# The prelude of a hypergraph layer kernel, written out per engine

**Trace summary.** How to read it: one execution, slowest core, us unless ns; L and a number is a source line. 1 busy time by engine, 2 the same in 40 slices (tenths; PEclk the granted TensorE clock), 3 DMA queues, 4 the chain that set the end, 5 groups by cost and what they waited for, 6 DMA issues and landing times.

```text
span 350.0 us, 10490 instructions
## 1 busy us (share of the span) xinstructions
PE 331.5 (95%) x2844; PEld 328.2 (94%) x2844; DVE 328.0 (94%) x1082; ACT 247.3 (71%) x588; POOL 214.6 (61%) x268
## 2 busy tenths in 40 slices
PE   1889999999999999999999999999999999999972
PEld 1879999999999999999999999999999999999971
DVE  3899999999999999999999999999999999999984
ACT  3476677777777777777778777777777777778644
POOL 3667755566776555577755556776555677755420
PEclk9999999999999999999999999999999999999997
DMA  7732222333331232343222234331232333210002
GB/s 221 187 77 76 63 75 78 88 96 105 105 102 65 85 92 76 104 105 105 76 89 75 87 93 105 105 99 67 88 91 75 105 105 105 75 60 16 32 33 90
DMA packets 31582, 31.27 MB, mean 89 GB/s; under 512 B 17968, under 2 KB 18640, under 8 KB 31568
## 3 DMA queue, kind: packets, MB, share of 16 engines
q1 hardware_dynamic: 31568, 31.11, 31.0%
HBM read 18.78 MB, written 8.39 MB: 78 GB/s over the span
## 4 chain that ended last, share of the span: by engine, by line
PE 90%; DVE 5%; DMA 2%; issue 1%; ACT 1%; SPq 0%; ACTq 0%; DVEq 0%
PE ys L436 16%; PE zr L410 16%; PE qs L453 8%; PE ys L441 8%; PE zr L415 8%; PE ps L392 8%; PE zr L424 7%; PE aps L379 4%; PE aps L377 4%; PE qs L458 4%; PE ps L397 4%; DMA w_in<-in_L_gnn_W_dram 2%; DVE r_lo L659 1%; PE zr L472 1%; DVE w_c L554 1%
## 5 line engine op out<-in xcount | busy, mean ns | idle before, releaser
L994 POOL TENSOR_TENSOR hb_hi<-ht,edge_inv 128x512 fp32r<-128x512 f32 x32 | 33.5, 1046 | 108.7 <-DVE edge_inv L729 108.7
L881 ACT ACTIVATE r<-v 128x512 f32<-128x512 f32 x64 | 40.5, 633 | 44.3 <-DVE v L577 44.3
L410 PE MATMUL zr<-w_hi,p_hi 128*128 128x256 f32 x256 | 64.4, 276 | 0.8 <-ACT p_hi L903 0.8
L410 PE MATMUL zr<-w_lo,p_hi 128*128 128x256 f32 x256 | 64.4, 276 | 0.0
L436 PE MATMUL ys<-w_hi,r_hi 128*128 128x256 f32 x256 | 61.4, 277 | 0.5 <-ACT r_hi L886 0.5
L436 PE MATMUL ys<-w_lo,r_hi 128*128 128x256 f32 x256 | 61.2, 276 | 0.0
L987 POOL TENSOR_TENSOR y_lo<-y,y_hi 128x256 fp32r<-128x256 f32 x64 | 47.4, 759 | 11.6 <-ACT y_hi L875 11.4
L577 DVE SCALAR_TENSOR_TENSOR v<-zr,node_inv,b_all 128x512 f32<-128x512 f32 x64 | 47.7, 745 | 3.3 <-PE zr L415 1.6
L415 PE MATMUL zr<-w_hi,p_lo 128*128 128x256 f32 x256 | 50.1, 277 | 0.0
L436 PEld LDWEIGHTS ys<-w_hi,r_hi 128*128 128x128 f32 x256 | 48.2, 188 | 0.9 <-issue 0.8
L410 PEld LDWEIGHTS zr<-w_hi,p_hi 128*128 128x128 f32 x256 | 48.0, 188 | 0.9 <-issue 0.9
(11 more groups left out here) (91 smaller groups left out, 987.8 us busy)
## 6 DMA issues: line engine op xcount, KB each, us to landing
adj_in<-in_adj_dram SPq DMA_DIRECT2D x32, 256.0 KB, 2.8
x_in<-in_x_dram SPq DMA_DIRECT2D x32, 256.0 KB, 2.6
out_dram<-out_sb SPq DMA_DIRECT2D x32, 256.0 KB, 2.0
w_in<-in_L_gnn_W_dram SPq DMA_DIRECT2D x2, 512.0 KB, 6.6
h_cols<-h SPq DMA_TRANSPOSE x30, 2.9
gamma_all<-in_L_gnn_gamma_dram SPq DMA_DIRECT2D x1, 256.0 KB, 7.2
b_all<-in_L_gnn_b_dram SPq DMA_DIRECT2D x1, 256.0 KB, 8.4
beta_all<-in_L_gnn_beta_dram SPq DMA_DIRECT2D x1, 256.0 KB, 8.4
```

The costliest lines, as they stand in the source:

```text
L410: pe.matmul(z_ps[t][:, cols], p_hi[:, k, at], w[:, k, cols], start=(k == 0 and w is w1_hi), stop=False)
L881: act.activation(r[:, t, :], v[:, t, :], ACT.Relu).then_inc(r_tile, 1)
```

**Timings so far.**

| | before |
|---|---|
| time, median of 3 runs | 351.95 us (351.78 to 352.3) |
| the profiled execution's own time | 351.89 us |
| its span in the profile | 350.0 us |
| granted TensorE clock, mean | 0.995 |
| TensorE busy (matmul) | 331.5 us, 95% |
| VectorE busy | 328.0 us, 94% |
| ScalarE busy | 247.3 us, 71% |
| GpSimd busy | 214.6 us, 61% |

**Computes.**

```python
def hypergraph_conv(x, adj, W, b):
    H = (adj != 0).astype(x.dtype)
    w = adj.reshape(N, -1)[:, :C]                 # first row of adj, per graph
    xw = jnp.einsum('ncd,hd->nch', x, W)
    Dn = jnp.einsum('nce,ne->nc', H, w)
    Dn = jnp.where(Dn > 0, 1.0 / Dn, 0.0)
    Be = H.sum(axis=1)
    Be = jnp.where(Be > 0, 1.0 / Be, 0.0)
    m = Be[:, :, None] * jnp.einsum('nce,nch->neh', H, xw)
    out = Dn[:, :, None] * jnp.einsum('nce,neh->nch', H, m)
    return out + b

h = relu(hypergraph_conv(x, adj, W1, b1))
h = layer_norm(h, gamma, beta)
y = hypergraph_conv(h, adj, W2, b2) + x
out = layernorm(x + y)                            # over the last axis, no weights
```

**Modification.** The two slots of number -2 and -1 are replaced by a `prelude` that is written out for each engine, and slot 0 gets an order of its own.

- TensorE: 8 and 12 transposes of the identity into a bank that nothing reads stand around the first transposes. Graph 0's matrix is built before W1 is transposed. W2 is transposed after graph 1's matrix, not before it. The row of beta is spread by a matmul with a broadcast column, between the two halves of graph 0's `project`.
- VectorE: scales W2 by gamma and by -1/512 in one pass that also gives the sum; the two-step sums, the shift and the centring are gone. In slot 0 the statistics of graph 0's first tile stand behind the splits of graph 1's matrix, and the split of r ahead of the second tile's statistics; p's split of graph 1 comes right after the means, ahead of the rest of the statistics.
- ScalarE: makes `hb_hi` of graph 0 and `hb_lo` of graph 1, centres W2, sums W2 times beta in slot 0 and not in slot -1, copies out the row of beta, and makes `y_hi` of graph 0 ahead of `x_hi` of graph 2.
- GpSimd: waits for `hb_lo` before it makes `x_lo` of graph 0, and makes W2 times beta only when graph 2's incidence is done. It no longer scales W2 by gamma, nor repeats beta's column.
- DMA queue: b1 comes ahead of b2, and x of graph 1 ahead of beta.

```diff
@@ -278,14 +272,9 @@
             if not isinstance(value, int) or value > 0:
                 eng.wait_ge(s, value)
 
-        def run(eng, slot, setup=None, ahead=2):
-
-
-
-            slot(-1, 0)
-            if setup:
-                setup()
-            slot(-1, 1)
+        def run(eng, slot, prelude, ahead=2):
+
+            prelude()
             for m in range(2):
                 slot(m, 0)
                 slot(m, 1)
@@ -327,10 +316,10 @@
             sp.dma_start(w2_in[:, :, :], W2.rearrange("(k p) h -> p k h", p=P)).then_inc(s_w2, 16)
             sp.dma_start(gamma_all[:, :], rows(gamma)).then_inc(s_gamma, 16)
             load_adj(0, 1)
+            sp.dma_start(b1_all[:, :], rows(b1)).then_inc(s_b1, 16)
             sp.dma_start(b2_all[:, :], rows(b2)).then_inc(s_b2, 16)
-            sp.dma_start(b1_all[:, :], rows(b1)).then_inc(s_b1, 16)
+            load_x(0, 1)
             sp.dma_start(beta_all[:, :], rows(beta)).then_inc(s_beta, 16)
-            load_x(0, 1)
 
             def slot(m, j):
                 if known(m, j + 2):
@@ -349,7 +338,11 @@
                     sp.dma_start(out_rows[2 * m + (j - 2)], out_sb[j % 2][:, :, :]) \
                       .then_inc(out_stored[j % 2], 16)
 
-            run(sp, slot, ahead=4)
+            def prelude():
+                slot(-1, 0)
+                slot(-1, 1)
+
+            run(sp, slot, prelude, ahead=4)
...
@@ -459,12 +452,19 @@
                                         stop=(k == CT - 1))
                 ins.then_inc(Q_done, 1)
 
-            def setup():
+            def warm(count):
+
+                for _ in range(count):
+                    pe.transpose(warm_ps, ident[:, :], ident[:, :])
+
+            def transpose_columns():
 
                 pe.wait_ge(s_wrow, 16)
                 for k in range(ET):
                     ins = pe.transpose(wcol_ps[:, k, :], wrow_in[:, k * P:(k + 1) * P], ident[0:N, 0:N])
-                ins.then_inc(s_ewT, 1)
+                ins.then_inc(s_colT, 1)
+
+            def transpose_w1():
 
                 pe.wait_ge(s_w1, 16)
                 for d in range(DT):
@@ -472,9 +472,8 @@
                         ins = pe.transpose(w1_ps[d][:, k * P:(k + 1) * P], w1_in[:, k, d * P:(d + 1) * P],
                                            ident[:, :])
                     ins.then_inc(s_w1T, 1)
-                pe.wait_ge(s_ewl, 1)
-
-            def setup_w2():
+
+            def transpose_w2():
 
                 pe.wait_ge(s_w2c, OT)
                 for k in range(HT_):
@@ -484,86 +483,119 @@
                     if k % 2:
                         ins.then_inc(s_w2T, 1)
 
-            def setup_beta():
-
-                pe.wait_ge(s_brep, OT)
+            def beta_row():
+
+                pe.wait_ge(s_bsum, OT)
                 for o in range(OT):
-                    ins = pe.transpose(beta_ps[:, o * P:(o + 1) * P], beta_rep[:, o, :], ident[:, :])
+                    ins = pe.matmul(beta_ps[:, o * P:(o + 1) * P], beta_col[:, o:o + 1].broadcast_to([P, P]),
+                                    ident[:, :], start=True, stop=True)
                 ins.then_inc(s_bT, 1)
+
+            def prelude():
+                warm(8)
+                transpose_h(-1, 2)
+                transpose_columns()
+                warm(12)
+                build_a(-1, 2)
+                transpose_w1()
+                aggregate_x(-1, 2)
+                transpose_h(-1, 3)
 
             def slot(m, j):
                 if known(m, j):
                     if number(m, j) == 0:
                         pe.wait_ge(s_w1h, DT)
                         pe.wait_ge(s_w1l, DT)
-                    hidden(m, j)
-                if number(m, j) == 0:
-                    setup_w2()
+                    hidden(m, j, 0)
+                    hidden(m, j, 1)
                 if known(m, j - 1):
                     if number(m, j) == 1:
                         pe.wait_ge(s_bw2, 1)
                     aggregate_y(m, j - 1)
                 if known(m, j + 1):
                     build_a(m, j + 1)
+                if number(m, j) == 0:
+                    transpose_w2()
                 if known(m, j):
                     transpose_r(m, j)
-                if number(m, j) in (-2, -1):
-                    transpose_h(m, j + 2)
                 if known(m, j + 1):
                     aggregate_x(m, j + 1)
                 if number(m, j) == 0:
-                    setup_beta()
                     pe.wait_ge(s_w2h, 2)
                     pe.wait_ge(s_w2l, 2)
                 if known(m, j):
                     project(m, j, 0)
+                    if number(m, j) == 0:
+                        beta_row()
                     project(m, j, 1)
 
             pe.wait_ge(s_const, 3)
-            run(pe, slot, setup)
+            run(pe, slot, prelude)
 
         @block.vector
         def _(dve):
-            def setup():
-
-                dve.wait_ge(s_ewT, 1)
+            def columns_out():
+
+                dve.wait_ge(s_colT, 1)
                 dve.tensor_copy(edge_w[:, :, :, 0], wcol_ps).then_inc(s_ewh, 1)
                 dve.wait_ge(s_ewh, 1)
                 dve.tensor_tensor(edge_w[:, :, :, 1], wcol_ps, edge_w[:, :, :, 0].bitcast(F32),
                                   ALU.subtract).then_inc(s_ewl, 1)
-                edge_weight(0, 0)
+
+            def split_w1():
                 for d in range(DT):
                     dve.wait_ge(s_w1h, d + 1)
                     dve.tensor_tensor(w1_lo[:, d, :], w1_ps[d][:, :], w1_hi[:, d, :].bitcast(F32),
                                       ALU.subtract).then_inc(s_w1l, 1)
 
-            def setup_w2_sums():
-
-                dve.wait_ge(s_w2g, OT)
-                dve.tensor_reduce(w2_part[:, :, :], w2_g[:, :, :].rearrange("p o (a b) -> p o a b", b=SUMS),
-                                  AX_X, ALU.add).then_inc(s_w2s, 1)
-
-            def setup_w2_centre():
-
-                dve.wait_ge(s_w2s, 1)
-                dve.tensor_reduce(w2_sum[:, :], w2_part[:, :, :], AX_X, ALU.add).then_inc(s_w2s, 1)
-                dve.wait_ge(s_w2s, 2)
-                dve.tensor_scalar(w2_shift[:, :], w2_sum[:, :], -1.0 / DH, None, ALU.mult).then_inc(s_w2m, 1)
-                dve.wait_ge(s_w2m, 1)
-                for o in range(OT):
-                    dve.tensor_scalar(w2_c[:, o, :], w2_g[:, o, :], w2_shift[:, o:o + 1], None,
-                                      ALU.add).then_inc(s_w2c, 1)
-
-            def setup_w2():
+            def scale_w2(o):
+
+                if o == 0:
+                    dve.wait_ge(s_gamma, 16)
+                    dve.wait_ge(s_w2, 16)
+                dve.scalar_tensor_tensor(w2_g[:, o, :], w2_in[:, o, :], -1.0 / DH, gamma_all[:, :], ALU.mult,
+                                         ALU.mult, accum_out=w2_shift[:, o:o + 1]).then_inc(s_w2g, 1)
+
+            def split_w2():
                 for k in range(2):
                     dve.wait_ge(s_w2h, k + 1)
                     dve.tensor_tensor(w2_lo[:, 2 * k:2 * k + 2, :], w2_ps[k],
                                       w2_hi[:, 2 * k:2 * k + 2, :].bitcast(F32),
                                       ALU.subtract).then_inc(s_w2l, 1)
 
-            def setup_beta_row():
-                dve.wait_ge(s_bT, 1)
-                dve.tensor_copy(beta_w2[:, :], beta_ps).then_inc(s_bw2, 1)
+            def hb_low_early(m, j):
+
+                wait(dve, edge_lo_done, ones_(m, j))
+                wait(dve, ht_tile, tiles(m, j, 1))
+                wait(dve, A_tile, tiles(m, j - 1, 1))
+                for k in range(ET):
+                    ins = dve.tensor_scalar(hb_lo[:, k, :], ht[:, k, :].bitcast(F32), edge_inv_lo[:, k:k + 1], None,
+                                            ALU.mult)
+                ins.then_inc(hb_lo_done, 1)
+
+            def prelude():
+                incidence(-1, 2)
+                columns_out()
+                edge_weight(0, 0)
+                edge_guard(-1, 2)
+                edge_recip(-1, 2)
+                edge_split(-1, 2)
+                hb_low_early(-1, 2)
+                for t in range(CT):
+                    split_a(-1, 2, t)
+                    node_weight(-1, 2, t)
+                incidence(-1, 3)
+                node_guard(-1, 2)
+                scale_w2(0)
+                node_recip(-1, 2)
+                split_w1()
+                node_inverse(-1, 2)
+                split_p(-1, 2)
+                edge_weight(0, 1)
+                edge_guard(-1, 3)
+                edge_recip(-1, 3)
+                edge_split(-1, 3)
+                scale_w2(1)
 
             def conv1_out(m, j, t):
 
@@ -736,13 +768,6 @@
                 dve.tensor_tensor(edge_inv_lo[:, :], edge_inv[:, :], edge_inv_hi[:, :].bitcast(F32),
                                    ALU.subtract).then_inc(edge_lo_done, 1)
 
-            def hb_low(m, j):
-                wait(dve, edge_lo_done, ones_(m, j))
-                wait(dve, A_tile, tiles(m, j - 1, 1))
```

(189 more changed lines are left out.)

**Forecast.** TensorE bounds the kernel, hardly waiting from 28.22 us, so only earlier setup counts. Gains of 1.2, 1.4 and 0.7 us sum to 3.3 us, less 0.4 us: 351.95 - 2.9 = 349.0 us, range 347.8 to 350.8 us.

**Outcome.** The kernel now needs 1.0% less time.

| | before | after |
|---|---|---|
| time, median | 352.12 us (6 runs, 351.78 to 354.47) | 348.87 us (6 runs, 347.9 to 349.39) |
| ratio to before, 95% interval | | 0.9895 (0.9874 to 0.9916) |
| span of the profiled execution | 350.0 us | 347.3 us |
| granted TensorE clock, mean | 0.995 | 0.995 |
| VectorE busy | 328.0 us | 322.3 us |

The kernel is 3.25 us faster by the medians, 2.7 us by the spans of the two profiled executions.

The account below looks back on a forecast made before the run.

Parts of the forecast that it names:

- The place to look at: Graph 1's first product with W1, at 28.22 us: every microsecond it starts earlier should come off the end.
- the deduction: 0.4 us taken off the 3.3 us sum, for ScalarE's added work and its waits in a fixed order.
- The early start of graph 0: Graph 0's matrix products go ahead of W1's transposes, with hb_hi and hb_lo made earlier: 1.2 us at its product with W1.
- VectorE free of the centring: Centring W2 moves to ScalarE, so graph 0's first tile waits 2.2 us less; new VectorE passes cost 0.8 us: net 1.4 us.
- the first two terms: The early start of graph 0, 1.2 us, and VectorE freed of centring W2, 1.4 us net.
- r's splits ahead of the statistics: On VectorE, r's splits no longer stand behind the second statistics pass (0.68 us) and its aggregation: 0.7 us gained.
- 0.4 us off for waits in a fixed order: Taken off the summed gain because ScalarE gets more to do and waits in a fixed order.
- The way to slower: ScalarE sums W2 times beta ahead of p's rounding for graph 1; if held up, TensorE waits, 353.0 us; slower 0.04.

**Why the prediction was right, and where it was not.**

The forecast was 349.0 us; the kernel takes 348.87 us, and 352.12 us before, a ratio of 0.9895 (0.9874 to 0.9916).

The main cause: ahead of graph 1's matrix TensorE no longer waits for VectorE's centring of W2 nor for GpSimd's hb_lo, the low part of the matrix's operand. The matrix starts on TensorE at 17.46 us and not at 20.45 us, 2.99 us earlier, of which some 0.9 us is only that W2's transposes now stand behind it; graph 1's first product with W1 starts 3.31 us earlier, and 2.7 us stay to the end. Two engines had to be relieved together for that. VectorE centred W2 (2.65 us) ahead of graph 0's v, its hidden layer ahead of the relu, and TensorE waited 0.76 us for the centred W2; GpSimd made W2 times beta (2.54 us from beta's landing at 14.9 us) ahead of graph 1's hb_hi and hb_lo, which ended at 20.35 us, and TensorE waited 0.39 us more.

With W2 times beta, hb_lo and beta's transfer put back to their old engine and place, and VectorE's relief kept, v started at 15.75 us, and graph 1's matrix still only at 20.55 us, 0.1 us behind the end of hb_lo; the span was 351.6 us, against 347.3 us changed and 350.0 us before, some 1.3 us of it because the products behind the wait ran at half the clock. With W2's scaling, sums and centring put back into the new order, and GpSimd's relief kept, the span was 349.6 us, with a fallen clock as well. With W2's part alone changed in the old kernel the time stayed (ratio 0.9988, 0.9969 to 1.0008), though v moved by only 0.43 us in that run.

- **The place to look at: right.** The forecast said that only the start of graph 1's product with W1, at 28.22 us, counts, as TensorE hardly waits behind it. It moved to 24.91 us, 3.31 us against a sum of 3.3 us ahead of the deduction. But the sum came out through errors of its terms, which the next points take apart: that 349.0 us is so close to 348.87 us is luck in good part.
- **The early start of graph 0, 1.2 us: too much.** Graph 0's product with W1 did start 1.75 us earlier, after a wait of 1.60 us for W1's low part, which VectorE makes only once graph 1's adjacency has landed and the incidence and a pass over W2 are done. Taken back (no idle transposes, W1's transposes first) it cost 0.8 us by the spans, which the intervals of the times don't separate from nothing. The 20 idle transposes, which the forecast didn't price, show no effect at the end: without them the span is 347.2 us, in an execution in which b2 landed earlier, so that GpSimd's residual of graph 0 and graph 1's hb_hi behind it weren't held up.
- **VectorE free of the centring, 1.4 us net: this is the step that failed.** The forecast took VectorE for what held graph 0 and 1, and never asked what graph 1's matrix waited for. v started 3.77 us earlier, far more than the 2.6 us of the first two terms, but v alone wins little: GpSimd's hb_lo, ready at 20.35 us, allowed the matrix 0.39 us at most. That the change takes W2 times beta out of the way of hb_hi and gives hb_lo to ScalarE was in no term; the later place of W2 times beta was named only as a risk. Without that part the matrix stands until 20.55 us and nothing is won. VectorE's centring did count, but also by a way that the forecast didn't have, through W2's transposes ahead of the matrix.
- **r's splits ahead of the statistics, 0.7 us: right in kind, and near in size.** From the first product of y to graph 1's product with W1 it takes 3.24 us and not 3.78 us, 0.54 us less; TensorE's waits for r_lo, 0.41 us in all, are gone from the trace. The stretch now also holds the products that spread beta's row (23.05 to 23.41 us), which stood ahead of y before; without them it is 0.90 us shorter.
- **0.4 us off for waits in a fixed order: the size fits by chance, the place doesn't.** It was put down to ScalarE. The loss is 0.48 us from graph 1's product to graph 2's matrix, and the one part of it with a clear place, 0.25 us, comes from GpSimd: y_lo of graph 0 stands behind graph 2's hb_hi, ends at 28.42 us and is waited for until 28.47 us. Before, it had ended over 1 us ahead of its use. The rest of the loss stays open.
- **The way to slower**, W2 times beta on ScalarE ahead of p's rounding, didn't come: the sums ran from 21.41 us, as soon as GpSimd's products were there, p_hi was ready at 23.26 us, and TensorE needed it only at 24.91 us.

**What to carry to other kernels.**

Ahead of a loop that one engine fills, ask what the first product that is late waits for on every engine, not only on the one that looks busiest: here two engines ended within two microseconds of each other, and relief for one alone was worth 0.4 us of span at best, against 2.7 us for both. Setup work for the weights belongs behind the operands of the next matrix on each engine, above all where it starts with a transfer that lands late. And where such a stall opens on TensorE, count also the products behind it, which may run at half the clock.

**What the hardware showed that was not expected.**

TensorE's clock can fall in the midst of a prelude. With W2's scaling, sums and centring back on GpSimd and VectorE in the new order, TensorE was idle in 12.0 to 13.6 us and in 14.6 to 15.2 us with four matmuls between, and the granted clock was 0.50 (1.2 GHz) in 15.2 to 18.5 us. The Trainium skill's page "TensorE: Matmul & The Clock Gate", section "What's actually happening", has the lower clock as the array's default, from which activity releases it; the trace agrees in the two levels, 0.50 here and 1.00 in 12.0 to 13.6 us. The pauses by themselves don't tell when it falls: in the changed kernel TensorE waited 0.76 us and then 1.60 us, and the clock read 1.00 in 13.2 to 16.5 us, while with W2 times beta and hb_lo back on GpSimd it waited 0.18 us and 1.60 us, and the clock read 0.52 in 13.0 to 16.5 us.

The clock column alone is not enough at the start of a trace. Without the 20 transposes that nothing reads it was 1.00 in this stretch:

```profile
8.00:12.50 4.50, 4.50 (x23) 4.50 (x23) 2.75 (x11) 2.47 (x6) 0.41 (x1) 1.00 1.04 313
```

while the products in it were 0.21 us apart:

```profile
8.19 0.42 PE L370 MATMUL aps<-hb_hi,ht 128*128 128x258 f32 x1
8.40 0.42 PE L372 MATMUL aps<-hb_lo,ht 128*128 128x256 f32 x1
...
12.87 0.28 PE L385 MATMUL ps<-a_hi,x_hi 128*128 128x256 f32 x1
12.98 0.28 PE L385 MATMUL ps<-a_hi,x_lo 128*128 128x256 f32 x1
```

The distance of the starts, 0.21 us and then 0.11 us, tells the pace there.

A pass of VectorE over two elements takes 0.16 us, but 1.19 us when a GpSimd pass started just before it. In the run with W2 times beta and hb_lo back on GpSimd:

```profile
13.93 1.27 POOL L1078 TENSOR_TENSOR res<-x,b_all 128x512 f32<-128x512 f32 x1 [5.58 <-DMA b_all<-in_L_gnn_b_dram]
14.03 1.19 DVE L768 TENSOR_TENSOR edge_inv_lo<-edge_inv,edge_inv_hi 128x2 f32<-128x2 f32 x1
...
15.14 0.68 DVE L556 SCALAR_TENSOR_TENSOR w_g<-w_in,gamma_all 128x512 f32<-128x512 f32 x1
15.16 3.04 POOL L1033 TENSOR_TENSOR w_b<-w_in,beta_all 128x512 f32<-128x512 f32 x2
```

It ends with GpSimd's pass, at 15.2 us. The Trainium skill's page "GPSIMD Engine Reference", section "Architecture", has GpSimd's read and write ports of the on-chip memory shared with VectorE, and the trace agrees with that. The next two rows show the other side: VectorE's scaling of half of W2 started 0.02 us ahead of GpSimd's products and took its usual 0.68 us, and the two products took 3.04 us, against 2.54 us in the kernel before. Where the scaling started in the midst of a GpSimd pass (16.33 us in the old kernel with W2's part alone changed), it took 1.32 us. In these rows the engine that started second paid.
